# Attention scores between the last two experts, a separate buffer for the rotated memory, and other places for the late pieces

## The chip, the cores and the metric

One core of one Trainium2 chip runs the kernel. The metric is the device time of one execution in microseconds (us); lower is better. The core has four engines that compute, each with its own queue of instructions that it works through in order: PE (TensorE, matrix products into PSUM), DVE (VectorE), ACT (ScalarE) and POOL (GpSimd). SP (SyncE) only starts DMAs here. Engines wait for each other on semaphores.

## The reference, cut to what matters

The input is x of 8 batches x 512 tokens x 128 values, fp32. It goes through two layers of the same form:

```
xn = layernorm(x);  x = x + s(xn) * silu(g(xn))
layer 0: s = attention with 16 heads of 8 values
         g = 2 loops of a mixture of 8 experts (z + sum_e cw[t,e] * W2_e silu(W1_e rmsnorm(z))), hidden 256
layer 1: s = recurrent memory: mem_r, mem_i = cumsum(mag * x * cos|sin(phi)) / sqrt(cumsum(mag)),
             rotated by phi_q:  mr*cq + mi*sq,  mi*cq - mr*sq;  then layernorm over the four
             contexts, a gelu MLP, and + x
         g = mixture of 8 experts, top 2, relu squared, hidden 128
```

## The kernel before, in words

Everything is written out by hand. The program goes over the 8 batches. For one batch the work has two parts.

**The loop part.** 35 points, q = 0 to 34. At points 0 to 15 and 19 to 34 PE multiplies one of 16 chunks of the experts' first weights (`chunk`, fp32 as three products of split operands), ACT takes SiLU of it into a ring of six tiles (`hid`, L896), and at every second chunk PE multiplies an expert's second weights (`expert`, L621), ACT weights the result (`weighted`, L880, experts 0 to 5) and POOL adds it to z (`accumulate`, L975), or DVE does both (`shares`, L1416, experts 6 and 7). Points 16 to 18 are the turn from the first loop over the experts to the second: rms norm, transposition, router. The last chunk, c = 15 at point 34, is followed by `expert(1, 6)` and `expert(1, 7)`.

Between the chunks stand 32 `unit`s (points in the table `UNIT_AT`, in batch 0 `UNIT_FIRST`): PE computes attention scores of two heads into two of the four banks of `ps_s` (L637) and DVE reduces them to row maxima (`max_of`, L1391). Unit n waits for the maxima of unit n - 2. The maxima are negated, split in three bf16 pieces (`negated_maxima`), transposed on PE (`shift_rows`), copied by ACT to `mpt` (L894, first half, at the chunk c = 3 of loop 1) or by DVE (second half), and go by DMA into extra rows of the queries, so that the second scores come out with the maximum subtracted.

Between the chunks stand also the pieces of layer 1 of the batch before (`late(b - 1, q, ...)` on each engine): attention output, x1, `yn`, `yT`, the memory, the eight experts of layer 1 (`f`: first product, `relu`, `y`: second product, `w`: weighting, `mixed`: the sum on POOL), the statistics, `hidden`, `ga`, gelu, `mlp`, `out`. The tables `PE_AT`, `ACT_AT`, `DVE_AT` and `POOL_AT` give the point of each piece; inside a point the order is that of the code of `late`. After the last batch the same pieces run alone, at the points of the tables `..._LAST` (the tail).

**The attention part.** 16 steps v. `scores(v, pair)` (L705) computes the scores of two heads, ACT takes Exp (L912, 128x1024), and `values(v)` (L718) multiplies with V into `ps_u`. `scores(v + 1)` is issued ahead of `values(v)` and waits for the Exp of step v that frees the same banks of `ps_s`. `values(0)` also waits for the last `shares` of loop 1, since it writes the bank that expert 7 used. Behind `values(0)` stands the second `shift_rows`, and in later steps the transposition, projections and router of the next batch.

Banks of `ps_u` alternate over a written order (`x_order`): each chunk or expert waits until ACT or DVE has emptied the bank of the one two places ahead. For `expert(1, 0)`, at point 22, that one is `mpt`.

Of the memory: at `rot_a` DVE computes `turns = mem_i * sq` and `mem_i = mem_i * cq` in place. Since `squares` on ACT (L854, squares of mem_r and mem_i for the variance) reads mem_i, DVE waits for both squares ahead of the second product. `acc`, the running sum of the magnitudes, is last read by the reciprocal (`recip`, L1333).

Of the kernel before, what the change touches and what calls it, by code (L numbers as in the profile page):

```python
# [27 lines left out]
ALU = mybir.AluOpType  # L28
# [47 lines left out]
def build(nc, x, first, second, w1, w2, v1, v2, rows, out):  # L76
    ctx = ExitStack()
    with ctx:
# [53 lines left out]
        ctxt = work[:, 0:4, :]  # L132
# [244 lines left out]
        def _(e):  # L377
# [198 lines left out]
            for b in range(B):  # L576
# [48 lines left out]
                def unit(n):  # L625
# [67 lines left out]
                def scores(v, pair):  # L693
                    g, kt = v // NT, v % NT
                    if v == 0:
                        e.wait_ge(w.max_ok, of.max_ok + UNITS - 1 + pair)
                        e.wait_ge(w.early_shift, of.early_shift + 64)
                    else:
                        e.wait_ge(w.p_ok, of.p_ok + 2 * (v - 1) + pair + 1)
                    if g == 2 and kt == 0:  # L700
                        e.wait_ge(w.late_shift, of.late_shift + 64)
                    for a in range(2):
                        half, j = heads(g)[2 * pair + a]
                        rows_ = slice(64 * half, 64 * half + 64)
                        i = e.matmul(ps_s[:, 2 * pair + a, :], k_st[rows_, j, kt * P:(kt + 1) * P], q_st[rows_, j, :],  # L705
                                     start=True, stop=True)
                    i.then_inc(w.s2_ps, 1)
# [351 lines left out]
        def _(e):  # L1059
# [210 lines left out]
            def late(b, q, at):  # L1270
# [66 lines left out]
                if q == at["rot_a"]:  # L1337
                    e.wait_ge(w.sc_ok, d.sc_ok + 2)
                    e.wait_ge(w.mem_ok, d.mem_ok + 2)
                    tt(turns, mem_i, sq, ALU.mult)  # L1340
                    e.wait_ge(w.sq_ok, d.sq_ok + 2)
                    link(tt(mem_i, mem_i, cq, ALU.mult))
# [207 lines left out]
```

## Time and profile before

| | |
|---|---|
| median of 3 runs | 1236.42 us (1236.1 to 1237.84) |
| the profiled execution | 1238.01 us, its span 1235.9 us |
| busy share of the span | PE 90%, PE weight load 59%, DVE 70%, ACT 62%, POOL 33% |
| mean granted TensorE clock | 0.969 of full speed |
| DMA | 30.10 MB moved, mean 24 GB/s |
| one batch in the steady state | 147 us |

The profile is one execution with every instruction's start and duration. A busy PE may still be spaced out by short gaps, and durations of matmuls overlap a little. Rows in the section below give, for a stretch, the start and duration of a run of like instructions; the bracket at the end of a row is the idle time of that engine just before it, and who ended it. Batch n and batch n + 1 repeat each other to within 0.1 us from batch 2 on, 147 us apart.

### The profile page before, as it was taken

How to read it: one execution, taken by the hardware profiler on the slowest of the kernel's cores; microseconds unless marked ns; L12 is line 12 of the kernel's file. 1: busy time of each engine (PE TensorE's matmuls, PEld its weight loads, DVE VectorE, ACT ScalarE, POOL GpSimd, SP SyncE). 2: the span in 40 equal slices, each digit the busy share in tenths (PEclk: the TensorE clock that was granted, in tenths of full speed). 3: DMA queues.
4: the chain of work that ended last, by engine and by line, in shares of the span. 5: the costliest groups of instructions: out<-in, count | busy, mean ns of one | idle time of the engine just before them, and what ended most of it. 6: DMA issues, size and time to landing. Idle time of an engine off the chain costs nothing.

```text
span 1235.9 us, 19106 instructions
## 1 busy us (share of the span) xinstructions
PE 1115.4 (90%) x7002; PEld 728.1 (59%) x7002; DVE 859.7 (70%) x1903; ACT 770.7 (62%) x1450; POOL 406.1 (33%) x347
## 2 busy tenths in 40 slices
PE   5899998999989998999999999899998999899767
PEld 4664476735767266753667446674576726676246
DVE  8675598556986489764895668955698647975173
ACT  2547674576755866478654777557674586646753
POOL 3222153413443143521525115252244314251033
PEclk9999998999999999999989999899998999999978
DMA  5100200011000110002000020001100010000000
GB/s 210 36 2 16 75 1 3 1 40 59 1 2 10 54 36 1 3 11 72 17 1 3 11 88 1 3 1 37 62 1 2 9 53 30 1 3 11 1 1 9
DMA packets 21572, 30.10 MB, mean 24 GB/s; under 512 B 2628, under 2 KB 17349, under 8 KB 21221
## 3 DMA queue, kind: packets, MB, share of 16 engines
q1 hardware_dynamic: 21480, 28.89, 7.2%
q8 instruction: 56, 0.92, 0.3%
q14 instruction: 36, 0.29, 0.1%
HBM read 20.07 MB, written 8.81 MB: 23 GB/s over the span
## 4 chain that ended last, share of the span: by engine, by line
PE 67%; ACT 17%; DVE 11%; issue 3%; POOL 1%; ACTq 0%; POOLq 0%; DVEq 0%
PE ps_u L621 18%; ACT probs L912 9%; PE ps_u L718 6%; PE ps_u L416 5%; PE ps_s L637 4%; PE ps_u L417 4%; PE ps_s L705 4%; PE ps_u L420 4%; DVE smax L1391 3%; PE ps_m L381 2%; PE ps_y L557 2%; PE ps_m L557 2%; PE ps_y L511 1%; ACT part_y L880 1%; PE ps_m L511 1%
## 5 line engine op out<-in xcount | busy, mean ns | idle before, releaser
L1391 DVE TENSOR_REDUCE smax<-ps_s 128x2 f32<-128x1024 f32 x256 | 305.0, 1218 | 98.4 <-PE ps_s L637 97.5
L912 ACT ACTIVATE probs<-ps_s 128x1024 f32<-128x1024 f32 x256 | 244.5, 1025 | 46.4 <-PE ps_s L705 45.8
L621 PE MATMUL ps_u<-w_sb,hid 128*128 128x128 f32 x2048 | 251.0, 277 | 17.6 <-ACT hid L896 9.8
L621 PEld LDWEIGHTS ps_u<-w_sb,hid 128*128 128x128 f32 x2048 | 245.0, 192 | 37.1 <-ACT hid L896 19.5
L896 ACT ACTIVATE hid<-ps_u 128x512 f32<-128x512 f32 x256 | 151.4, 598 | 163.3 <-PE ps_u L420 162.0
L975 POOL TENSOR_TENSOR z<-z,part_y 128x512 f32<-128x512 f32 x96 | 124.9, 1301 | 226.2 <-ACT part_y L880 224.2
L880 ACT ACTIVATE part_y<-ps_u,cw 128x128 f32<-128x128 f32 x384 | 109.4, 370 | 93.9 <-PE ps_u L621 88.4
L718 PE MATMUL ps_u<-probs,v_aug 128*32 128x512 f32 x1024 | 136.4, 605 | 7.1 <-ACT probs L912 7.1
L416 PE MATMUL ps_u<-x_hi,w_hi 128*128 128x512 f32 x256 | 124.4, 486 | 9.7 <-ACT hid L896 5.9
L705 PE MATMUL ps_s<-q_st,k_st 64*128 64x512 bf16 x512 | 90.4, 385 | 24.2 <-ACT probs L912 21.8
L637 PE MATMUL ps_s<-k_st,q_st 64*128 64x512 bf16 x512 | 94.2, 403 | 13.9 <-DVE smax L1391 13.7
L420 PE MATMUL ps_u<-x_lo,w_hi 128*128 128x512 f32 x256 | 103.1, 403 | 0.8 <-DVE x_lo L1132 0.8
L417 PE MATMUL ps_u<-x_hi,w_lo 128*128 128x512 f32 x256 | 103.5, 404 | 0.0
L705 PEld LDWEIGHTS ps_s<-q_st,k_st 64*128 64x128 bf16 x512 | 21.3, 93 | 107.7 <-ACT probs L912 100.9
L416 PEld LDWEIGHTS ps_u<-x_hi,w_hi 128*128 128x128 f32 x256 | 49.5, 193 | 47.0 <-issue 24.9
L637 PEld LDWEIGHTS ps_s<-k_st,q_st 64*128 64x128 bf16 x512 | 20.1, 94 | 68.7 <-DVE smax L1391 33.0
L1022 POOL TENSOR_TENSOR mix<-mix,o_sb 128x512 f32<-128x512 f32 x24 | 33.9, 1413 | 71.7 <-ACT o_sb L849 71.6
L420 PEld LDWEIGHTS ps_u<-x_lo,w_hi 128*128 128x128 f32 x256 | 49.4, 193 | 13.0 <-DVE x_lo L1132 1.3
L1038 POOL COPY xin<-x_next 128x512 f32<-128x512 f32 x8 | 4.9, 609 | 157.5 <-DVE x L1282 157.5
L1264 DVE RECIPROCAL oden<-ps_m 128x16 f32<-128x16 f32 x32 | 8.2, 257 | 65.3 <-PE ps_m L381 65.3
L994 POOL TENSOR_TENSOR sp<-euler,sg 128x32 f32<-128x32 f32 x8 | 49.5, 6184 | 7.8 <-DVE sg L1296 7.8
L417 PEld LDWEIGHTS ps_u<-x_hi,w_lo 128*128 128x128 f32 x256 | 50.0, 195 | 2.7
(292 smaller groups left out, 1843.5 us busy)
## 6 DMA issues: line engine op xcount, KB each, us to landing
scr_q<-work SPq DMA_DIRECT2D x8, 384.0 KB, 2.8
scr_k<-work SPq DMA_DIRECT2D x8, 384.0 KB, 2.5
q_st<-scr_q SPq DMA_DIRECT2D x32, 96.0 KB
k_st<-scr_k SPq DMA_DIRECT2D x32, 96.0 KB
x_next<-in_x SPq DMA_DIRECT2D x8, 256.0 KB, 2.7
q_st<-scr_q SPq DMA_DIRECT2D x32, 64.0 KB
k_st<-scr_k SPq DMA_DIRECT2D x32, 64.0 KB
out<-outb SPq DMA_DIRECT2D x8, 256.0 KB, 2.7
```

The lines of the kernel that those rows point to most:

```text
L416: e.matmul(u, hi[:, cols], m_hi[:, :], start=True, stop=False)
L417: e.matmul(u, lo[:, cols], m_hi[:, :], start=False, stop=False)
L420: e.matmul(u, hi[:, cols], m_lo[:, :], start=False, stop=True).then_inc(done, 1)
L621: i = e.matmul(bank[:, t * P:(t + 1) * P], hid[:, m % RING, t * P:(t + 1) * P], w2_sb[:, m, :], start=c == 0, stop=c == 1)
L637: i = e.matmul(ps_s[:, 2 * (n % 2) + half, :], q_st[rows_, j, t * P:(t + 1) * P], k_st[rows_, j, :], start=True, stop=True)
L705: i = e.matmul(ps_s[:, 2 * pair + a, :], k_st[rows_, j, kt * P:(kt + 1) * P], q_st[rows_, j, :], start=True, stop=True)
L718: i = e.matmul(ps_u[32 * a:32 * a + 32, g % 2, :], v_aug[:, kt * H + HJ * half + j, :], probs[:, v % 2, a, :], start=kt == 0, stop=kt == N ...
L880: i = a(part_y[:, n % 2, t, :], bank[:, t * P:(t + 1) * P], ACT.Copy, scale=cw[:, t, ex:ex + 1])
L896: a(hid[:, c % RING, :], x_of("u", loop, c), ACT.Silu).then_inc(w.h_ok, 1)
L912: a(probs[:, v % 2, 2 * pair:2 * pair + 2, :], ps_s[:, 2 * pair:2 * pair + 2, :], ACT.Exp, scale=float(HD) ** -0.5).then_inc(w.p_ok, 1)
L975: e.tensor_tensor(z[:, :, :], z[:, :, :], part_y[:, n % 2], ALU.add).then_inc(w.za_ok, 1)
L1391: e.tensor_reduce(smax[:, t, first:first + 3:2], ps_s[:, bank:bank + 2, :], AX.X, ALU.max).then_inc(w.max_ok, 1)
```

## The change

Four kinds of edit.

1. `scores(0, 0)` and `scores(0, 1)` are no longer issued ahead of the attention steps but between `expert(1, 6)` and `expert(1, 7)`. This holds for all 8 batches. (The function is only moved up in the text.)
2. The rotated memory `mem_i * cq` goes to `acc` in place of `mem_i`, `rot_b` reads it there, and the wait for `squares` is gone.
3. Places in a batch (pieces of the batch before): ACT `squares` 21 to 18. PE `f[2]` 9 to 10, `f[7]` 18 to 19. DVE `wgt` 12 to 9, `recip` 12 to 14, `ga` 27 to 26. POOL `xin` 2 to 5, `c1` 8 to 5, `sigmoid` 5 to 6, `ynb` 30 to 27. Units 3 (6 to 5), 9 (12 to 13), 11 (13 to 14) and 23 (27 to 26).
4. Places in the tail: PE `hid[0]` 21 to 18. ACT `gate` 2 to 0, `yT` 4 to 5, `w` from (12, 13, 14, 14, 15, 18) to (11, 13, 13, 14, 14, 17). DVE `sg` 5 to 4, `wgt` 11 to 8, `mem_i` 16 to 14. (POOL `sum01` changes too, but is not run in the tail.)

```
                         if c == C0 - 1:
+                            if loop:
+                                scores(0, 0)
+                                scores(0, 1)
                             expert(loop, E0 - 1)
...
                 if more:
                     nx = per_batch[b + 1]
-                scores(0, 0)
-                scores(0, 1)
                 for v in range(4 * NT):
...
                     tt(turns, mem_i, sq, ALU.mult)
-                    e.wait_ge(w.sq_ok, d.sq_ok + 2)
-                    link(tt(mem_i, mem_i, cq, ALU.mult))
+                    link(tt(acc[:, :], mem_i, cq, ALU.mult))
                 if q == at["rot_b"]:
                     e.wait_ge(w.rot_in, d.rot_in + 2)
                     tt(ctxt[:, 2, :], wc, turns, ALU.add).then_inc(w.ri_ok, 1)
-                    tt(ctxt[:, 3, :], mem_i, ws[:, :], ALU.subtract).then_inc(w.ri_ok, 1)
+                    tt(ctxt[:, 3, :], acc[:, :], ws[:, :], ALU.subtract).then_inc(w.ri_ok, 1)
```

## Rows read from the trace of the kernel before

**Rows 1.** The chain that ended last, by engine, of the page.
```profile
PE 67%; ACT 17%; DVE 11%; issue 3%; POOL 1%; ACTq 0%; POOLq 0%; DVEq 0%
```

**Rows 2.** Waits over the whole span: engine, line, releaser, us in total, times, longest.
```profile
PE ps_u L621 <- ACT mpt L894: 7.5, 7, 1.1
```

**Rows 3.** Timeline of the end of batch 5's loop part: start us, us, engine, instruction.
```profile
836.89 3.73 PE L621 MATMUL ps_u<-w_sb,hid 128*128 128x128 f32 x32
...
837.71 1.28 ACT L912 ACT_TABLE_LOAD   x1
...
840.56 0.60 PE L705 MATMUL ps_s<-q_st,k_st 64*128 64x512 bf16 x4
840.67 1.12 DVE L1416 SCALAR_TENSOR_TENSOR z<-ps_u,cw,z 128x128 f32<-128x128 f32 x4 [0.46 <-PE ps_u L621]
840.99 3.77 ACT L912 ACTIVATE probs<-ps_s 128x1024 f32<-128x1024 f32 x4 [2.00 <-PE ps_s L705]
...
842.76 0.19 DVE L1403 TENSOR_TENSOR mp<-mrest,mp 128x32 bf16<-128x32 f32 x1
...
843.30 1.07 PE L718 MATMUL ps_u<-probs,v_aug 128*32 128x512 f32 x8
...
844.51 0.70 PE L705 MATMUL ps_s<-q_st,k_st 64*128 64x512 bf16 x4
```

**Rows 4.** Timeline of DVE, then ACT, then PE, in batch 6, points 17 to 22.
```profile
931.74 0.68 DVE L1336 SCALAR_TENSOR_TENSOR mem<-mem,inv 128x512 f32<-128x512 f32 x1
...
938.24 0.60 ACT L896 ACTIVATE hid<-ps_u 128x512 f32<-128x512 f32 x1 [4.88 <-PE ps_u L420]
...
943.08 1.17 ACT L854 ACTIVATE probs<-mem 128x512 f32<-128x512 f32 x2
944.12 0.56 ACT L894 COPY mpt<-ps_u 24x512 bf16<-24x512 bf16 x1
...
944.74 2.05 PE L621 MATMUL ps_u<-w_sb,hid 128*128 128x128 f32 x16 [1.07 <-ACT mpt L894]
```

**Rows 5.** Timeline of batch 6, points 13 and 14, ACT and PE.
```profile
916.46 1.16 ACT L849 ACTIVATE o_sb<-ps_m,cw 128x128 f32<-128x128 f32 x4
...
917.67 0.51 PE L416 MATMUL ps_m<-y_hi,v_hi 128*128 128x512 f32 x1
```

**Rows 6.** POOL and DVE side by side, batch 6 first, then the tail.
```profile
892.49 6.29 POOL L994 TENSOR_TENSOR sp<-euler,sg 128x32 f32<-128x32 f32 x1 [0.73 <-DVE sg L1296]
898.75 2.71 POOL L975 TENSOR_TENSOR z<-z,part_y 128x512 f32<-128x512 f32 x2
...
900.35 1.39 DVE L1073 TENSOR_SCALAR probs<-probs 128x512 f32<-128x512 f32 x1
...
1185.08 5.43 POOL L994 TENSOR_TENSOR sp<-euler,sg 128x32 f32<-128x32 f32 x1 [2.69 <-DVE sg L1296]
...
1188.41 0.43 DVE L1073 TENSOR_SCALAR probs<-probs 128x512 f32<-128x512 f32 x1
```

**Rows 7.** Timeline of batch 6, points 27 to 31, DVE and PE.
```profile
959.27 0.86 DVE L1082 BATCH_NORM_STATS2 bn_n<-x_next 128x6 f32<-128x128 f32 x4
...
973.99 2.35 DVE L1391 TENSOR_REDUCE smax<-ps_s 128x2 f32<-128x1024 f32 x2 [0.90 <-PE ps_s L637]
...
975.87 0.50 PE L416 MATMUL ps_u<-x_hi,w_hi 128*128 128x512 f32 x1 [0.68 <-ACT hid L896]
```

**Rows 8.** Timeline of the tail, PE and DVE.
```profile
1171.77 1.16 PE L471 MATMUL ps_y<-c_second,hT 128*128 128x128 f32 x8 [0.68 <-ACT hT L819]
...
1173.75 0.69 DVE L1281 TENSOR_TENSOR x<-ps_y,gate 128x512 f32<-128x512 f32 x1 [3.36 <-ACT gate L816]
...
1202.69 0.50 PE L416 MATMUL ps_s<-y_hi,v_hi 128*128 128x512 f32 x1 [1.64 <-ACT fr L838]
...
1204.47 3.65 PE L511 MATMUL ps_s<-v_sb,fr 128*128 128x128 f32 x16 [0.82 <-ACT hT L849]
...
1207.96 1.89 PE L521 MATMUL ps_u<-w1g,work 128*128 128x256 f32 x8
```

More of the change, by code:

```diff
@@ L262, in build @@
-        ACT_AT = dict(gate=0, hT=0, yT=4, tg=5, turns=15, sqrt=7, relu=(8, 9, 9, 11, 14, 15, 18, 19), w=(12, 13, 17, 18, 21, 22), squares=21, mix=25, gelu=29, gT=(31, 31))
-        ACT_LAST = dict(gate=2, hT=0, yT=4, tg=5, turns=14, sqrt=7, relu=(6, 8, 8, 10, 11, 14, 17, 18), w=(12, 13, 14, 14, 15, 18), squares=20, mix=28, gelu=29, gT=(30, 31))
-        DVE_AT = dict(sums=0, norm=0, x1=2, yn=3, split=3, sg=5, acc=5, phase=7, residue=9, rank=9, cw2=11, wgt=12, wc=12, mem_r=12, mem_i=17, recip=12, mem=17, rot_a=21, rot_b=22, share=(25, 25), var=26, ga=27, out=32)
@@ L265, in build @@
-        DVE_LAST = dict(sums=0, norm=0, x1=2, yn=3, split=3, sg=5, acc=4, phase=7, residue=9, rank=9, cw2=10, wgt=11, wc=12, mem_r=12, mem_i=16, recip=13, mem=17, rot_a=19, rot_b=26, share=(22, 22), var=26, ga=28, out=29)
-        POOL_AT = dict(scale=3, xin=2, c0=4, sigmoid=5, c1=8, rot=19, sum01=22, sumsq=21, sum23=22, mixed=(14, 15, 16, 19, 20), var=24, ynb=30)
-        POOL_LAST = dict(scale=3, xin=3, c0=4, sigmoid=5, c1=8, rot=19, sum01=22, sumsq=23, sum23=22, mixed=(14, 15, 16, 17, 18), var=23, ynb=24)
+        UNIT_AT = (2, 3, 3, 5, 7, 7, 8, 8, 10, 13, 13, 14, 15, 16, 18, 18, 18, 19, 20, 22, 23, 25, 26, 26, 28, 29, 30, 30, 31, 31, 32, 32)
@@ new lines, in build @@
+        PE_AT = dict(back=0, on=1, att=2, yT=5, mag=5, lg=5, ph=7, f=(7, 8, 10, 11, 13, 14, 17, 19), y=(11, 12, 15, 16, 19, 21, 22, 25), stats=26, hidden=(26, 28), gT=(30, 30), mlp=33)
+        PE_LAST = dict(back=0, on=1, att=4, yT=5, mag=5, lg=5, ph=6, f=(7, 8, 9, 11, 13, 14, 17, 19), y=(11, 12, 15, 16, 19, 21, 22, 23), stats=26, hidden=(26, 30), gT=(30, 30), mlp=32, cols=(21, 25, 25, 25), hid=(18, 23, 26, 29))
+        ACT_AT = dict(gate=0, hT=0, yT=4, tg=5, turns=15, sqrt=7, relu=(8, 9, 9, 11, 14, 15, 18, 19), w=(12, 13, 17, 18, 21, 22), squares=18, mix=25, gelu=29, gT=(31, 31))
@@ new lines, in build @@
+        ACT_LAST = dict(gate=0, hT=0, yT=5, tg=5, turns=14, sqrt=7, relu=(6, 8, 8, 10, 11, 14, 17, 18), w=(11, 13, 13, 14, 14, 17), squares=20, mix=28, gelu=29, gT=(30, 31))
+        DVE_AT = dict(sums=0, norm=0, x1=2, yn=3, split=3, sg=5, acc=5, phase=7, residue=9, rank=9, cw2=11, wgt=9, wc=12, mem_r=12, mem_i=17, recip=14, mem=17, rot_a=21, rot_b=22, share=(25, 25), var=26, ga=26, out=32)
+        DVE_LAST = dict(sums=0, norm=0, x1=2, yn=3, split=3, sg=4, acc=4, phase=7, residue=9, rank=9, cw2=10, wgt=8, wc=12, mem_r=12, mem_i=14, recip=13, mem=17, rot_a=19, rot_b=26, share=(22, 22), var=26, ga=28, out=29)
@@ L268, in build @@
+        POOL_AT = dict(scale=3, xin=5, c0=4, sigmoid=6, c1=5, rot=19, sum01=22, sumsq=21, sum23=22, mixed=(14, 15, 16, 19, 20), var=24, ynb=27)
+        POOL_LAST = dict(scale=3, xin=3, c0=4, sigmoid=5, c1=8, rot=19, sum01=21, sumsq=23, sum23=22, mixed=(14, 15, 16, 17, 18), var=23, ynb=24)
         UNIT_FIRST = (7, 7, 7, 7, 8, 8, 8, 9, 9, 11, 12, 13, 14, 16, 18, 18, 18, 19, 20, 22, 24, 25, 26, 27, 28, 29, 30, 31, 31, 32, 33, 33)
@@ L639, in unit, with scores @@
                     i.then_inc(w.s1_ps, 1)
+                def scores(v, pair):
+                    g, kt = v // NT, v % NT
+                    if v == 0:
+                        e.wait_ge(w.max_ok, of.max_ok + UNITS - 1 + pair)
+                        e.wait_ge(w.early_shift, of.early_shift + 64)
+                    else:
+                        e.wait_ge(w.p_ok, of.p_ok + 2 * (v - 1) + pair + 1)
+                    if g == 2 and kt == 0:
+                        e.wait_ge(w.late_shift, of.late_shift + 64)
+                    for a in range(2):
+                        half, j = heads(g)[2 * pair + a]
+                        rows_ = slice(64 * half, 64 * half + 64)
+                        i = e.matmul(ps_s[:, 2 * pair + a, :], k_st[rows_, j, kt * P:(kt + 1) * P], q_st[rows_, j, :],
+                                     start=True, stop=True)
+                    i.then_inc(w.s2_ps, 1)
                 def v_product():
@@ L670, in _ @@
                         if c == C0 - 1:
+                            if loop:
+                                scores(0, 0)
+                                scores(0, 1)
                             expert(loop, E0 - 1)
@@ L691, in _ @@
                         late(b - 1, q, PE_AT)
[L693 to L707, printed above, removed]
                 def values(v):
@@ L732, in _ @@
                     nx = per_batch[b + 1]
-                scores(0, 0)
-                scores(0, 1)
                 for v in range(4 * NT):
@@ L1340, in late @@
                     tt(turns, mem_i, sq, ALU.mult)
[L1341 to L1342 removed]
+                    link(tt(acc[:, :], mem_i, cq, ALU.mult))
                 if q == at["rot_b"]:
```

5 lines of the change are left out of this document (1 added, 4 removed).

## The prediction, on record before the changed kernel ran

> **What bounds the kernel now.** I read the page's chain of the work that ended last first. It lies on PE for 67% of the span, on ACT for 17%, on DVE for 11% [rows 1]: PE's order bounds the kernel, and time is to be had only where PE waits. The table of waits says who makes it wait; the stall that touches this change is the one of expert 0 of loop 1 on ACT's copy of `mpt`, 7.5 us in 7 waits, once in each batch that carries late pieces [rows 2]. Then I laid the timelines of the four engines side by side in one steady batch, at each place that the diff touches [rows 3 to 7], and in the tail [rows 8]. What the reader is to see in each: does PE stand idle there, and is the piece that moves what it waits for.
>
> **1. The first scores between experts 6 and 7.** Before, 32 expert matmuls run from 836.89, the four of the scores start at 840.56, and ACT, whose table has been loaded since 837.71 + 1.28 = 838.99, has waited 2.00 us when the first Exp starts at 840.99 [rows 3]. Half of the experts end near 838.85 (836.89 + 3.73 less the 0.16 by which matmul rows overlap, in half). The scores add at most 0.60, so two Exp's of some 0.95 each (3.77 for four) run from about 839.2 to 841.2 under expert 7, which now ends near 841.2 in place of 840.6. The scores of step 1 then find their banks free. So `values(0)` no longer waits for Exp. What is late next: it waits for DVE's z of expert 7. That takes 1.12 us from its start and has shifted with expert 7 by 0.55: 840.67 + 1.12 + 0.55 = 842.35, against 843.30 before, 0.95 us earlier. The next limit is behind it, the second `shift_rows`. Its input was ready at 842.76 + 0.19 = 842.95 [rows 3], hidden under `values(0)`; now it is ready at 843.5 and `values(0)` ends near 843.4, so there is no cover left and PE goes on at 843.5. With four short transpositions, some 0.4, the scores of step 2 start near 843.95, against 844.51, and ACT's Exp of step 2 gains as much. From there PE and ACT run the old pattern, shifted.
> Bounds: if the transpositions take no longer than the 0.15 or so between the end of `values(0)` and the scores today (843.30 + 1.07 to 844.51), the gain is 0.8; if they come as late behind their input as the scores do today (844.51 less 842.95, 1.55), the scores start at 845.05 and the edit loses 0.55. The first is nearer, since today's 1.55 is filled by `values(0)`. I take 0.55 per batch, 8 batches: **4.4 us**, bounds -4.4 and 6.4.
>
> **2. The squares, and the memory's buffer.** At point 21 ACT spends 943.08 to 944.12 on the two squares, directly ahead of the copy to `mpt`, and expert 0 starts after 1.07 us of idle PE, at 944.74 [rows 4]. At point 18 the squares stand in the idle 4.88 us ahead of the first SiLU of loop 1 (938.24) [rows 4]; DVE is done with the memory at 931.74 + 0.68 = 932.4 [rows 4], and ACT's weighting ahead of them, some 1.1 us, ends near 933.4, so they take 933.4 to 934.6 and stay covered until 938.2. Their price there is nothing; without the cover it would be 1.2. The copy then starts 1.04 earlier. PE's own queue is ready 1.07 earlier, so PE gains about 0.95 in each of 7 batches: **6.6 us**, bounds 0 (DVE, which runs through without a gap there, turns out to hold the next bank) and 7.5 [rows 2]. The new buffer removes a wait, not an instruction: in the batches the squares end ahead of DVE's turn, so it is worth 0 there; in the tail it frees DVE, but `rot_b` also needs POOL's two products, so I count it with part 5.
>
> **3. Units 9 and 11, f[2], f[7], wgt, recip.** Unit 9, some 0.4 on PE, stood ahead of expert 5; behind it, expert 5 ends 0.4 earlier, so ACT's weighting and then w[1] (916.46, 1.16) end earlier, and f[5], which waited for w[1] at 917.67, starts up to 0.4 earlier [rows 5]. Unit 11 fills what PE had idle there. DVE does the same work in other order (the reciprocal behind the three maxima in place of ahead). f[2] and f[7] only change sides with a chunk; PE's sum is the same. I take 0.25 in 7 batches: **1.8 us**, bounds 0 and 2.8.
>
> **4. POOL's pieces, ga, unit 23, unit 3.** None is on PE's path, if the covers hold. Unit 3 stands now ahead of the transposition of `yn`, which PE's next products wait for, and no longer ahead of chunk 7: 0.4 later, 0.4 less behind it, 0. `ga` at 26 puts DVE's wait for the second `hidden` ahead of the statistics of the next batch (0.86 and some 0.4 for what goes with them, 1.25 us), which now fall between `ga` and the maxima of point 28. DVE had 0.90 idle before the maxima of point 30, and PE 0.68 idle at point 31, waiting for ACT [rows 7]: 1.25 less 0.90 leaves 0.35, under the 0.68. Cost 0; 0.35 x 7 = 2.5 us if that cover is gone. POOL's `next_scale` then holds POOL's queue until about 971; the additions behind it are needed by ACT only after 976. `c1` and `xin` ahead of the power move POOL's 6.29 us power [rows 6] to about 895 or 897, and its end from 898.8 to 902 or 903.5; DVE needs it for the ranks, near 904.4.
> The rule to weigh here is about DVE and POOL. In the rows, DVE's L1073 takes 1.39 us beside POOL's additions, and 0.43 us in the tail in the middle of the power (1188.41 within 1185.08 to 1190.51) [rows 6]. So large POOL additions hold DVE up and the power does not; with the power moved over L1072 and L1073 DVE gains about 1 us, which no one waits for. The Trainium skill, page "SBUF — State Buffer", section "Who interferes with whom", says that a DVE instruction in a two-port mode and a GpSimd instruction exclude each other for the whole of an instruction; by that rule the phase work would stand until the power ends. The tail's row speaks against it for this power, though not for the additions.
>
> **5. The tail.** The gate's table load and SiLU go ahead of the hT copy, into idle ACT. The attention product ends at 1171.77 + 1.16 = 1172.93, and DVE, which waited for the gate, started at 1173.75: 0.8. `sg` ahead of the scan: 0.3. Then w[2] ahead of the turns, and hid[0] at 18. PE waited 1.64 (for relu 5) before f[7] at 1202.69 and 0.82 (for w[2]) before y[4] at 1204.47, and ran hid[0], 1.89, after it [rows 8]. Now hid[0] stands in the first wait, and w[2] is long done; relu 5 is about 1.1 later, behind w[2]. Followed through, y[4] starts where it did, and what comes after is 1.9 shorter, and waits less for w[5] and for the rotation, bounded by POOL's products. I take 2.2. Sum **3.3 us**, bounds 0.8 (only the gate) and 0.8 + 0.3 + 2.46 + 1.89 = 5.5.
>
> **Sum.** 4.4 + 6.6 + 1.8 + 3.3 = 16.1 us off the profiled execution's 1238.01, which lies 1.6 above the median of the runs; off 1236.42 it gives 1220.3. The terms of parts 1 and 3 rest on chains followed, of which something usually leaks, so I take 15.4: **1221.0 us**. What a measurement can tell from no change here is 0.2%, 2.5 us.
>
> **The rivals.** (a) The early scores give nothing: the transpositions come as late as z and `mp` make them. For: both now hang on expert 7, which moves 0.55 back. Against: 0.95 of slack at `values(0)`. 1221.0 + 4.4 = 1225.4. (b) The power holds DVE: L1072 and L1073 start at 902.5 in place of 899.4, the maxima of units 6 and 7 follow, unit 8 on PE waits 0.7 and ACT's relu 2 and SiLU behind it some 0.5; 0.5 to 1 us in 7 batches, 1224.5 to 1228. For: 1.39 against 0.43 for one instruction [rows 6]. Against: the tail's row. This is also what the Trainium skill's rule on that page would make of the time. (c) PE's stall at expert 0 is not ACT's but returns as a wait for a router or an addition: 1221.0 + 6.6 = 1227.6. (d) The other sign: the power ends too late. DVE waits for it in order, so each microsecond past 904.4 delays rank, cw2, w[0] and the weighting of expert 5. It eats 1 us of slack, and then costs one for one. To make the kernel slower by 2.5 us it must eat 18.5 us in 7 batches, 2.6 each: the power would end after 908. At 910 it gives 1221.0 + 7 x 4.6 = 1253. Against: its input is there at 894 and its own length is 6.29. (e) A stall of the same size forms elsewhere in each batch, for example unit 27 behind the statistics and ACT's gelu: within 2.5 of 1236.4.
>
> **How the numbers follow.** Forecast 0.64, its own range 1217 to 1224. (a) 0.12, (b) 0.08, (c) 0.07, (d) 0.04, (e) 0.05. Range 1216 to 1229: it holds the forecast, (a), (b) and (c), less their far ends. Faster by over 0.2%: 0.64 + 0.12 + 0.08 + 0.07 = 0.91, of which I give 0.02 away. Within: 0.06. Slower: 0.05.
>
> **What the profile after would show.** Part 1: Exp rows starting under expert 7, before the last `shares`; step 2's scores some 0.55 earlier against expert 6. Part 2: no wait of L621 on L894, `squares` within ACT's gap at point 18. Part 3: f[5] without its wait. Part 4: the power beside L1072 at 0.43 each; DVE's statistics behind `ga`; PE still waiting for ACT at point 31. Part 5: DVE's L1281 right behind the attention product, hid[0] ahead of f[7]. Wrong if a batch is not about 1.7 us shorter than 147.

## The result, and the profile after

The changed kernel takes 1229.12 us, median of 5 runs (1225.59 to 1229.57), against 1236.42 (1234.88 to 1237.84): ratio 0.9936, interval 0.992 to 0.9953, 7.3 us faster. The forecast was 1221.0, with 1216 to 1229 as its range: four of the five runs lie 0.1 to 0.6 above its upper end, the fifth inside. It held the way, and hardly the size. The profiled execution took 1229.21 with a span of 1227.1, 8.8 less than before; the other 1.5 between 7.3 and 8.8 is that before's profiled execution lay above its median. A little over half of the 15.4 that I took is missing.

The page's chain of the work that ended last has more of PE and less of the others than [rows 1]:

```profile
PE 72%; ACT 15%; DVE 9%; issue 3%; POOL 1%; ACTq 0%; DVEq 0%; POOLq 0%
```

In the table of waits the row of [rows 2], PE at expert 0 for ACT's copy of `mpt`, is gone. Two other rows moved, PE's wait for ACT's Exp ahead of the second scores and its wait for DVE's maxima ahead of a unit's scores. Before, then after:

```profile
PE ps_s L705 <- ACT probs L912: 21.8, 43, 0.9
PE ps_s L637 <- DVE smax L1391: 13.7, 12, 1.9
```

```profile
PE ps_s L653 <- ACT probs L913: 10.9, 27, 0.5
PE ps_s L637 <- DVE smax L1391: 19.9, 18, 1.9
```

The early scores took 10.9 us of waits for Exp away, 1.4 a batch, but part 1 is worth only 2.9 (below): behind the wait that goes stands the next one. The wait for the maxima grew by 6.2 and is now PE's largest.

To find out where the time went, I cut both PE timelines at the same instructions and took the distances between their starts, batch by batch. Ahead of expert 0 of loop 1 stands the transposition of `zs`, the normalized `z` that the second loop over the experts reads; the "front" of the tail is the stretch from the last values product to the first chunk of the tail, and what is "behind" runs from there to the end. Wherever the clock does not come in, the distances agree within some 0.02 us from batch to batch (but for one batch of the seven in the second row, 0.3 longer in both kernels, and one in the third, 0.16 longer), so a change of 0.1 can be read. Sums over seven batches:

| from, to | before | after | change |
|---|---|---|---|
| start, first values product (batch 0) | 106.84 | 104.22 | -2.6 |
| values product, chunk 0 of the next batch (x7) | 234.58 | 236.47 | +1.9 |
| chunk 0, transposition of `zs` (x7) | 368.61 | 367.46 | -1.2 |
| transposition of `zs`, expert 0 of loop 1 (x7) | 108.85 | 106.29 | -2.6 |
| expert 0, statistics, MLP (x7) | 256.02 | 255.70 | -0.3 |
| MLP, values product (x7) | 62.23 | 57.80 | -4.4 |
| last values product, chunk 0 of the tail | 49.01 | 48.18 | -0.8 |
| chunk 0 of the tail, end | 49.76 | 50.98 | +1.2 |

The rows of part 1 belong together, -4.4 and +1.9: 0.36 a batch. The large miss is the fourth row: part 2 was to take 6.6 out of it and took 2.6. The forecast's own sign of being wrong, a batch that is not about 1.7 us shorter than 147, came: from one values product to the next a batch takes 146.6 to 146.8 in five cases and only in two 145.1 and 145.3. (Before, it takes 146.9 to 147.0 from batch 3 on, but 147.6 from batch 2 to 3; that batches repeat within 0.1 holds from batch 3.)

**Part 1, the end of the loop part.** Timeline of PE, ACT and DVE of the kernel after, batch 6, the places of [rows 3]:

```profile
977.46 0.60 PE L653 MATMUL ps_s<-q_st,k_st 64*128 64x512 bf16 x4
977.99 2.05 PE L621 MATMUL ps_u<-w_sb,hid 128*128 128x128 f32 x16
...
981.35 1.07 PE L721 MATMUL ps_u<-probs,v_aug 128*32 128x512 f32 x8 [0.77 <-DVE z L1416]
982.52 0.38 PE L381 MATMUL ps_m<-ident_b,mp 128*24 128x128 bf16 x4
982.83 0.61 PE L653 MATMUL ps_s<-q_st,k_st 64*128 64x512 bf16 x4
...
977.89 1.94 ACT L913 ACTIVATE probs<-ps_s 128x1024 f32<-128x1024 f32 x2 [0.21 <-PE ps_s L653]
...
980.08 1.13 DVE L1416 SCALAR_TENSOR_TENSOR z<-ps_u,cw,z 128x128 f32<-128x128 f32 x4 [1.32 <-PE ps_u L621]
...
982.18 0.19 DVE L1403 TENSOR_TENSOR mp<-mrest,mp 128x32 bf16<-128x32 f32 x1
```

As forecast, the Exp's run under expert 7, `values(0)` waits for `z` of expert 7 alone, and behind it the second shift sets the scores of step 2. The transpositions start 982.52 - 982.37 = 0.15 behind `mp`, and the scores 0.31 behind those. Against the start of expert 6 (975.58 here, 836.89 in [rows 3]) step 2 begins at 7.25 in place of 7.62: 0.37 earlier, not 0.55. Expert 6 to the end of expert 7 grew from 3.67 to 4.40 (975.58 to 979.98, the next scores), 0.73 where I had put 0.55 for the four scores.

**Part 2 and the clock.** First the PE timeline before, batch 6, then after, batch 4, from the same instruction on (the eight short products of the logits):

```profile
931.21 1.67 PE L389 MATMUL ps_u<-c_first,xT 128*128 128x12 f32 x8 [0.18 <-ACT xT L901]
932.81 1.04 PE L637 MATMUL ps_s<-k_st,q_st 64*128 64x512 bf16 x4
934.74 0.61 PE L637 MATMUL ps_s<-k_st,q_st 64*128 64x512 bf16 x2 [0.90 <-DVE smax L1391]
935.28 0.79 PE L416 MATMUL ps_m<-y_hi,v_hi 128*128 128x512 f32 x1
...
938.49 1.16 PE L511 MATMUL ps_y<-v_sb,fr 128*128 128x128 f32 x8
```

```profile
632.29 1.03 PE L389 MATMUL ps_u<-c_first,xT 128*128 128x12 f32 x8 [0.18 <-ACT xT L902]
633.25 0.60 PE L637 MATMUL ps_s<-k_st,q_st 64*128 64x512 bf16 x4
635.75 0.61 PE L637 MATMUL ps_s<-k_st,q_st 64*128 64x512 bf16 x2 [1.89 <-DVE smax L1391]
636.28 0.79 PE L416 MATMUL ps_u<-x_hi,w_hi 128*128 128x512 f32 x1
...
639.85 1.91 PE L511 MATMUL ps_y<-v_sb,fr 128*128 128x128 f32 x8
```

The same instruction has two durations: the eight products of L389 1.67 or 1.03, the eight of L511 1.16 or 1.91, a chunk product 0.63 or 0.40. The windows view of the changed kernel names the reason, in its granted clock (the number behind POOL's; first number of a row: the stretch, then its length):

```profile
630.50:636.00 5.50, 3.43 (x21) 2.15 (x21) 5.43 (x10) 3.98 (x9) 1.48 (x2) 0.96 0.00 0
636.00:642.40 6.40, 6.40 (x20) 4.46 (x19) 6.06 (x20) 1.96 (x4) 2.25 (x2) 0.50 0.00 0
642.40:646.20 3.80, 3.76 (x23) 2.22 (x21) 3.49 (x15) 2.70 (x8) 0.44 (x1) 1.00 0.00 0
```

0.50 is the level of 1.2 GHz, 1.00 that of 2.4. In both kernels PE runs 6 to 7 us of most batches at 1.2 GHz here, some time behind its wait for `zs` (1.17 to 1.23). But in the batch shown of before, the stretch begins near 931.4, ahead of the wait for the maxima: the slower logits and units are done before DVE is, and PE's idle time there is 0.90 in place of 1.89. After, it begins in that idle time and lies whole on chunks and on L511. Over the seven batches the idle time ahead of unit 16 is 1.89, 1.89, 1.58, 1.21, 1.00, 0.90 and 0.90 before, and 1.89 in each after; that is 3.9 of the 6.2 by which the wait for the maxima grew (nearly all of the rest is the 0.39 of part 4). So the gain of about 1 was there, and 1.2 GHz on work that nothing hides took it back. ACT's side is as forecast: `squares` stand in its gap, at 634.32, and the copy to `mpt` starts at 645.54, behind `hT` and without the squares.

### The profile page after: what moved, and what is told of

Its sections match the earlier page's. It is cut to its first block, busy times and chain, and to the rows that moved or that the text cites. A ratio compares the mean times of both kernels' runs of the same rounds, so it can differ in the third digit from the quotient of the medians.

```text
span 1227.1 us, 19106 instructions
## 1 busy us (share of the span) xinstructions
PE 1117.4 (91%) x7002; PEld 729.6 (59%) x7002; DVE 860.2 (70%) x1903; ACT 773.7 (63%) x1450; POOL 409.9 (33%) x347
## 4 chain that ended last, share of the span: by engine, by line
PE 72%; ACT 15%; DVE 9%; issue 3%; POOL 1%; ACTq 0%; DVEq 0%; POOLq 0%
PE ps_u L621 18%; ACT probs L913 8%; PE ps_u L721 6%; PE ps_u L416 6%; PE ps_s L637 5%; PE ps_u L417 4%; PE ps_u L420 4%; PE ps_s L653 4%; PE ps_m L381 3%; PE ps_y L557 2%; PE ps_y L511 2%; PE ps_m L557 2%; DVE z L1416 2%; PE ps_m L511 2%; DVE smax L1391 2%
## 5 line engine op out<-in xcount | busy, mean ns | idle before, releaser
L976 POOL TENSOR_TENSOR z<-z,part_y 128x512 f32<-128x512 f32 x96 | 130.9, 1364 | 165.4 <-ACT part_y L881 164.4
L653 PE MATMUL ps_s<-q_st,k_st 64*128 64x512 bf16 x512 | 88.2, 384 | 13.2 <-ACT probs L913 10.9
L420 PEld LDWEIGHTS ps_u<-x_lo,w_hi 128*128 128x128 f32 x256 | 49.7, 194 | 12.7 <-DVE x_lo L1133 0.8
L721 PEld LDWEIGHTS ps_u<-probs,v_aug 128*32 128x32 f32 x1024 | 20.4, 107 | 58.3 <-issue 44.0
L1023 POOL TENSOR_TENSOR mix<-mix,o_sb 128x512 f32<-128x512 f32 x24 | 32.8, 1365 | 66.3 <-ACT o_sb L850 66.3
L1023 POOL TENSOR_TENSOR mix<-mix,hT 128x512 f32<-128x512 f32 x16 | 22.0, 1374 | 95.2 <-ACT hT L850 94.9
```

What stands on the lines that cost most here:

```text
L420: e.matmul(u, hi[:, cols], m_lo[:, :], start=False, stop=True).then_inc(done, 1)
L721: i = e.matmul(ps_u[32 * a:32 * a + 32, g % 2, :], v_aug[:, kt * H + HJ * half + j, :], probs[:, v % 2, a, :], start=kt == 0, stop=kt == N ...
L976: e.tensor_tensor(z[:, :, :], z[:, :, :], part_y[:, n % 2], ALU.add).then_inc(w.za_ok, 1)
```

## The experiments

A "fill" below is a group of products whose sums nobody reads; no kernel leaves out any of the work. All distances are of the profiled execution.

**Single parts.** Before with part 1 alone, with part 2 alone (and the buffer), and with the four tail tables of the change (and the buffer).

> The kernel before with the first scores between experts 6 and 7 and nothing else changed. Theory A (the trace after is the pattern: scores of step 2 start 0.37 us earlier, measured from expert 6): 8 x 0.37 = 3.0 us faster, 1233.4. Theory B (what I forecast, 0.55 per batch): 4.4 us, 1232.0. Rival C (the gain is given back at once, because z and the maxima hang on expert 7): no change. In the profile, the distance from mlp to values(0) falls from 8.89 to 8.26 in each batch under A and B, and the distance from values(0) to the next batch's chunk 0 grows by 0.26 under A, 0.1 under B, 0.6 under C.

> The kernel before with the memory's buffer and squares at 18 instead of 21, nothing else. Schedule theory (my forecast): the wait of expert 0 on the copy to mpt goes in all 7 batches, from the transposition of zs to expert 0 of loop 1 takes 14.4 us in each in place of 15.4, 6.6 us faster, 1229.8. Clock theory: the wait goes, and what decides is how many matmuls fall into the stretch in which TensorE runs at the lower of its two clock levels; that stretch begins and ends at other places from batch to batch, so the distance takes between 14.1 and 15.7, and the sum of the gain is 2 to 6 us.

> The kernel before with the memory's buffer and the four tables of the tail as in the changed kernel, batches unchanged. Schedule theory (my forecast): the tail is 3.3 us shorter. What the changed kernel's trace shows: 0.8 gained up to the first f product, 1.3 lost up to f[6] at the lower clock, nothing after. If that loss belongs to the tables, the whole is 0.4 us slower (within 0.5 of the kernel before, on 1236.4). If it was a chance of where the lower clock fell, this run gains 0.8 to 2.

```diff
  (scores only)
+ if loop:
+     scores(0, 0)
+     scores(0, 1)
  expert(loop, E0 - 1)
  (squares only)
- squares=21
+ squares=18
- link(tt(mem_i, mem_i, cq, ALU.mult))
+ link(tt(acc[:, :], mem_i, cq, ALU.mult))
  (tail only: hid[0] 21 to 18, gate 2 to 0, w (12, 13, 14, 14, 15, 18) to (11, 13, 13, 14, 14, 17), sg 5 to 4, wgt 11 to 8, mem_i 16 to 14, ...)
```

Measured against before (1236.55, 17 runs): scores only 1229.94, 0.9951 [0.9933, 0.9969]; squares only 1230.65, 0.9953 [0.9941, 0.9965]; tail only 1238.2, 1.0013 [1.0004, 1.0021]. Part 1 is worth the same 0.36 a batch as in the whole change (33.74 and 8.26, against 33.47 and 8.89); by its chain part 1 would give 3 us, and the rest of its 6.6 lies where its code is that of before, such as 45.09 from the tail's chunk 0 to the end in place of 49.76. Squares only came close to the forecast's 6.6: it took 5.9 off the distance to expert 0 (108.85 to 102.98), more than in the whole change. The new tail tables alone come out 1.6 slower by the medians, but by the distances of the tail they take 1.1 off its front and add 1.3 behind: 0.2. The same run shows how far the stretch to expert 0 moves though the tables of a batch are before's and the wait for `mpt` still stands: it took 104.82 in place of 108.85, with 1.89 of idle time ahead of unit 16 in six of its seven batches. So differences of a few us in this stretch cannot be laid to an edit as long as the clock is not held.

**The clock, by a fill.** The changed kernel with eight products ahead of unit 16, in the 1.89 in which PE waits for DVE; and the kernel before with the same.

> The changed kernel with eight products of weights, 0.23 us each, issued on TensorE ahead of unit 16 at point 18, in the 1.9 us in which it waits for DVE's maxima; their result is overwritten by chunk 0. Clock theory: the lower clock level follows that idle stretch and then covers chunk 0, f[7], y[4] and chunk 1; with the idle filled the level stays at 2.4 GHz, the distance from the transposition of zs to expert 0 is 14.2 us or less in all 7 batches (15.6 in five of them in the changed kernel), 7 us or more faster than the changed kernel, about 1221. Schedule theory (that distance is set by DVE's chain of maxima and router, whatever the clock): no change from the changed kernel, 1229, or up to 1 us slower.

> The kernel before with one thing more: eight products of w1_lo and w1_hi, whose sums nobody reads, on PE ahead of unit 16 in batches 1 to 7. Clock theory: PE keeps 2.4 GHz through the chunks behind them, so the stretch from the transposition of zs to expert 0 falls from 15.4 to 12.8 plus the wait for the copy to mpt, which is still there (about 1.0): 13.8, seven times, so 10 to 11 us faster, 1226. The share of part 2 is then what is left to the changed kernel with the same products, 1217.88. Rival, the chains of my forecast alone (DVE's maxima and the copy to mpt set this stretch, whatever PE's clock is): 15.3 as before, no change, 1236.

```diff
  if (UNIT_AT if b else UNIT_FIRST)[n] == q:
+     if b and n == 16:
+         for c2 in range(8):
+             e.matmul(x_of("u", 1, 0), w1_lo[:, c2 * P:(c2 + 1) * P], w1_hi[:, 0:S], start=True, stop=True)
      unit(n)
```

The changed kernel with the fill takes 1217.88, 0.9853 [0.983, 0.9876]: 11.2 us less than without it, for 56 products more. Its PE timeline, batch 4, beside that of after above:

```profile
630.78 0.60 PE L637 MATMUL ps_s<-k_st,q_st 64*128 64x512 bf16 x4
631.31 2.11 PE L710 MATMUL ps_u<-w_hi,w_lo 128*128 128x512 f32 x8
633.35 0.39 PE L637 MATMUL ps_s<-k_st,q_st 64*128 64x512 bf16 x2
633.67 0.51 PE L416 MATMUL ps_u<-x_hi,w_hi 128*128 128x512 f32 x1
...
635.69 1.05 PE L511 MATMUL ps_y<-v_sb,fr 128*128 128x128 f32 x8
```

The work behind unit 16 runs at 0.40 and 1.05 again, and the stretch is 12.76 in place of 15.6. In two of its seven batches it was 14.3: there the fill itself came out at 1.2 GHz (3.20 for the eight). Before with the fill takes 1232.07, 0.996 [0.9941, 0.998], in 12 runs that spread from 1225.89 to 1237.52, so 4 to 6 us and not the 10 expected (the kernel before, run beside it and beside all that follow here, had medians of 1237.93 and 1237.83). The profiled one, at 1225.89, has 13.80 in five batches as expected, 15.36 in one, and 16.85 in one where the fill took

```profile
342.63 3.78 PE L691 MATMUL ps_u<-w_hi,w_lo 128*128 128x512 f32 x8
```

A fill that is itself slow stands in PE's way. That the schedule alone sets this stretch, the rival, is out; that eight products there always hold the clock is out too.

**Parts 1 and 2 together, and the change with before's tail tables.**

> The kernel before with part 1 and part 2 together (the early scores, the squares at point 18, the memory's buffer) and no other place moved. By the terms that the two runs alone gave (0.9951 and 0.9953) it is 11 to 12 us faster than before, 1225. If the other moved places of the change are worth what I gave them (1.8 and 3.3), it is slower than the whole change; if their tail tables cost 1 us, as the tail alone showed, and the rest of them gains 1, it is equal to it, 1229 at most. Clock theory: the stretch from the transposition of zs to expert 0 is 15.3 to 15.5 in most batches, as with the squares alone, not 14.5.

> The changed kernel with the tail tables of the kernel before. Theory: the new tail tables gain 1 us ahead of chunk 0 of the tail and lose 1.3 behind it, since chunks 1 and 2 no longer pause for ACT there and chunks 3 and on do; so the stretch ahead is 49.0 in place of 48.2, what follows falls from 51.0 to 49.7, and the sum is the same within 1 us, 1228.7. Rival, by my forecast's part 5: 2 to 3 us slower, 1232.

```diff
  (scores and squares: the changed kernel, all tables of before but squares=18)
  (old tail: the changed kernel with PE_LAST, ACT_LAST, DVE_LAST and POOL_LAST of before)
```

Scores and squares: 1232.74 (12 runs, 1222.97 to 1237.17), 0.9951 [0.9928, 0.9974]. Their sum by the two runs alone would be 0.9904, outside the interval: together the two parts gave by the median no more time than either of them alone. Against scores only, part 2 took nothing off the distance to expert 0 (107.34, then 107.93), where it took 5.9 off before's. PE no longer waits for `mpt` in this kernel, and yet the distance to expert 0 is 15.3 to 15.5 in each batch, as before. One such batch:

```profile
783.87 0.61 PE L637 MATMUL ps_s<-k_st,q_st 64*128 64x512 bf16 x4
786.37 0.61 PE L637 MATMUL ps_s<-k_st,q_st 64*128 64x512 bf16 x2 [1.89 <-DVE smax L1391]
786.90 0.79 PE L416 MATMUL ps_m<-y_hi,v_hi 128*128 128x512 f32 x1
...
790.30 2.08 PE L511 MATMUL ps_y<-v_sb,fr 128*128 128x128 f32 x8
```

Squares only has code of the same kind there, and in its batch 3 unit 16, after the same idle time, took

```profile
492.65 0.39 PE L637 MATMUL ps_s<-k_st,q_st 64*128 64x512 bf16 x2 [1.89 <-DVE smax L1390]
```

with 12.7 for the stretch. So after part 2 a batch takes 12.7 to 15.7 between these marks, by the level of the clock. The old tail tables give 1230.82, 0.9948 [0.9931, 0.9965], by their interval not to be told from the change's 0.9936; front 49.28 and 49.6 behind, as the theory had it (49.0 and 49.7). On this kernel the new tables gain 1.7 by the medians, on before they lost 1.6; the distances of the tail say 0.3 and 0.2 lost in both, so the medians do not tell what the tables are worth.

**The clock held everywhere.** The same four kernels with fills at more places: eight products ahead of unit 16, four more warming products at the start, and in the tail 22, 8 and 6 ahead of the transposition of `yn`, chunk 3 and `y[2]`. The last kernel has the eight in batch 0 too and ten in place of six ahead of `y[2]`.

> The changed kernel with the eight products ahead of unit 16, four more warming products at the start, and in the tail such products into a free bank at three waits of PE: 22 ahead of the transposition of yn, 8 ahead of chunk 3 and 6 ahead of y[2]. Clock theory: the stretch to expert 0 is 12.8 in each batch, the tail behind its chunk 0 falls from 47.0 to about 44 or less since its chunks run at 0.40 in place of 0.63, and the start loses no time: 1212 to 1215. Rival (the extra products stand in PE's way and the waits in the tail end later by as much): 1217 to 1220.

> The kernel before with all the extra products of the changed kernel with fills (1206.1): eight ahead of unit 16, four more at the start, and in the tail 22, 8 and 6. It asks what the change is worth once PE keeps 2.4 GHz. Clock theory: by the distances of the two kernels with eight products the change is then worth 0.36 a batch for part 1, 13.80 less 12.77 = 1.03 for part 2, 0.18 for part 3 and 0.06 for unit 23, 1.63 x 7 = 11.4, and 1 to 3 in the tail: 1218 to 1221. Rival, that the change is worth no more than the 7.3 it showed: 1213 to 1214.

> Parts 1 and 2 alone, with the same extra products. The squares at point 18 give their whole 1.03 a batch now: the stretch to expert 0 is 12.8. What is missing against the changed kernel with them is part 3 and unit 23 (0.24 x 7 = 1.7) and the tail (front 1.1, behind it 0 to 2.2): 1209 to 1211. Rival, that the moved places matter for the stretch to expert 0: it stays above 13.5 in place of 12.8 and the time is 1214 or more.

> The changed kernel with the tail tables of before and the same extra products. With PE at 2.4 GHz through the tail, part 5 can be read as I followed it: front 1.1, and 2.2 behind chunk 0 for w[2] and hid[0], so 3.3 slower than with the new tables, 1209.4. Clock theory alone says only that the 1.3 that the new tables lost is gone: at least 1.1 slower, 1207.2.

> The changed kernel with the same extra products, the eight ahead of unit 16 in batch 0 too, and ten in place of six ahead of y[2] in the tail. In batch 0 chunks 0 to 2 and the units between them ran at 1.2 GHz after two waits of 0.87 and 1.11: nine chunk products at 0.63 in place of 0.40 and six pairs at 0.61 in place of 0.39, so up to 2 us less: 1204 to 1205. If that stretch is set by DVE's maxima, it gives nothing, 1206.

```diff
- WARM = 10
+ WARM = 14
  (and the eight ahead of unit 16, as in the fence above)
+ def fill(n):
+     for c in range(0 if more else n):
+         e.matmul(ps_u[:, 0, :], w1_lo[:, c % 8 * P:(c % 8 + 1) * P], w1_hi[:, 0:S], start=True, stop=True)
  if q == at["yT"]:
+     fill(22)
  if kind == "f" and q == at["f"][n]:
+     fill({3: 8}.get(n, 0))
  if kind == "y" and q == at["y"][n]:
+     fill({2: 6}.get(n, 0))
```

| kernel | us (range) | ratio | batch 0 | `zs` to expert 0, x7 | tail front | tail behind |
|---|---|---|---|---|---|---|
| before | 1236.42 | 1 | 106.84 | 108.85 | 49.01 | 49.76 |
| changed | 1229.12 | 0.9936 | 104.22 | 106.29 | 48.18 | 50.98 |
| before, fills | 1222.52 (1221.93-1224.01) | 0.9884 [0.987, 0.9899] | 106.79 | 96.72 | 47.44 | 49.34 |
| scores and squares, fills | 1212.37 (1211.78-1213.98) | 0.9803 [0.9788, 0.9817] | 109.90 | 89.43 | 48.55 | 44.91 |
| old tail, fills | 1209.35 (1207.59-1214.48) | 0.9786 [0.9764, 0.9808] | 107.41 | 89.37 | 48.00 | 44.88 |
| changed, fills | 1206.1 (1203.51-1208.4) | 0.9747 [0.9725, 0.9768] | 107.01 | 89.38 | 46.57 | 44.67 |
| changed, fills in batch 0 too | 1206.27 (1203.63-1210.15) | 0.9754 [0.9732, 0.9775] | 104.54 | 89.36 | 45.57 | 44.60 |

In the kernels with these fills each batch is the same: 13.80 to 13.83 where the wait for `mpt` stands, 12.75 to 12.79 where it doesn't. All 35 batches of the five profiled executions kept 2.4 GHz here, against 10 of 14 in the two kernels that have the same eight products and no others; why, no run shows. What it was before, in batch 4 of before with fills, is that wait, at 2.4 GHz throughout:

```profile
643.42 2.05 PE L630 MATMUL ps_u<-w_sb,hid 128*128 128x128 f32 x16 [1.08 <-ACT mpt L907]
```

The change is worth 16 us with the fills (1222.52 to 1206.1), twice what it is without; the rival (7.3 again) is out. But not all of the 16 is the change: before with fills still has 49.34 behind chunk 0 of the tail, where the two kernels with the same tail tables have 44.9; its chunks 0 to 2 there and two stretches behind them ran at 1.2 GHz. Less these 4.4, some 12 are left. A batch takes 145.5 in before with fills and 143.8 in the changed kernel with them, 1.6 less: what the forecast said of a batch holds once the clock is held. The stretch to expert 0 with parts 1 and 2 alone is 12.8, so the moved places play no part in it. The old tail with fills is 3.2 slower than the new, as the term of my part 5 (3.3) has it, yet by the distances only 1.7: 1.4 in front and 0.3 behind. Nor is the 1.4 clean: the last kernel, with the same tables and fill in front, has 45.57 there, 1.0 less than the changed kernel with fills. For scores and squares, 6.3 slower than the change where I expected 3 to 5, 2.9 lies in batch 0. The fill in batch 0 took 2.5 off its profiled batch 0, whose unit 16 and chunks ran at 0.39 and 0.40, but its median is that of the kernel without it: inconclusive. That profiled execution (1203.63, mean granted clock 0.999) stood at 2.4 GHz from 100 to 1190 us. The last two are 2.5% below before and, by the ratios, 1.9% below the changed kernel, for about 100 extra products.

## Why the forecast was right in sign and too large in size

Two steps failed, one of part 2 (it held PE's durations for given) and the last of part 5 (it let a wait for ACT go that only moved); the term of part 1 was mis-sized.

**Part 1: 4.4, measured 2.9.** The mechanism was right in each step. The term was mis-sized by what four scores cost PE between two experts, 0.73 and not 0.55, which delays `z` and so the second shift. 0.36 x 8 = 2.9. The optimistic bound (0.8 a batch) failed on 0.15 + 0.31 between `mp` and the scores; the rival that the scores give nothing did not come.

**Part 2: 6.6, worth 7.3 at 2.4 GHz, 2.6 in the measured kernel.** The step that failed: "PE's own queue is ready 1.07 earlier, so PE gains about 0.95 in each of 7 batches". It holds if the work ahead of expert 0 keeps its durations. With the clock held, 96.72 - 89.38 = 7.3, or 1.05 a batch. That it is part 2 alone shows in scores and squares with fills, 89.43. In the kernels as they are, 1.2 GHz costs this stretch 108.85 - 96.72 = 12.1 us before and 106.29 - 89.38 = 16.9 after: 4.8 us of the gain went there, since in before part of the slow work stood in PE's idle time and in after it doesn't. Rival (c), a wait for a router or an addition in its place, would have given about this time, but no such wait came: PE works through the stretch, at 1.2 GHz. What I had not looked at is what PE's products take there and the idle time ahead of unit 16. Why the slow stretch begins later in after was not settled. Counted from `zs` it begins 4.4, 6.6, 2.9, 2.4, 2.2, 2.0 and 1.9 us behind in the batches of before, and 4.7 to 5.2 in six of after, 6.9 in one. Squares only and scores and squares have nearly the same instructions there and differ (12.7 to 15.5 a batch against 15.3 to 15.5), and tail only differs from before with the same tables. So that 1.2 GHz took the gain is shown by the fills; that it would do so in each kernel that drops this wait is not.

**Part 3: 1.8, measured 1.2 to 1.3** (0.17 to 0.18 a batch). Chunk f[5], which waited for w[1], starts at once. Timeline of PE after, batch 6, against [rows 5]; no bracket, no wait:

```profile
910.52 0.50 PE L416 MATMUL ps_m<-y_hi,v_hi 128*128 128x512 f32 x1
```

**Part 4: 0, measured a gain of 0.3** (0.05 a batch between expert 0 and MLP). The rule about DVE beside POOL came out as the tail's row had it and not as the rule. POOL and DVE of after, batch 6:

```profile
889.62 5.44 POOL L995 TENSOR_TENSOR sp<-euler,sg 128x32 f32<-128x32 f32 x1
...
892.59 0.43 DVE L1073 TENSOR_SCALAR probs<-probs 128x512 f32<-128x512 f32 x1
893.05 0.43 DVE L1074 TENSOR_SCALAR probs<-probs 128x512 f32<-128x512 f32 x1
```

0.43 in the middle of the power, in all seven batches, where [rows 6] had 1.39 beside an addition, as each of before's seven has: rival (b) is out, and so is (d), since the power ended 25.3 behind chunk 0 of its batch (895.06 - 869.80), which is 902 in the time of [rows 6], as forecast, and before DVE needed it. The Trainium skill, page "SBUF — State Buffer", section "Who interferes with whom", says that when DVE is in a two-port mode, whichever of the two engines issues first holds the shared ports for its whole instruction and blocks the other. By that rule both would have waited to the end of the power; they did not (whether L1073 runs in such a mode, no run here shows). The forecast overlooked the other end of the move: with `c1` earlier, DVE's scan (L1300, now L1301) stands beside a product and an addition of POOL in place of the power, and takes 1.64 in place of 1.21. For `ga` the cover held. DVE goes from the statistics to the maxima without a gap, and PE stands at the unit for 0.39:

```profile
962.54 0.86 DVE L1083 BATCH_NORM_STATS2 bn_n<-x_next 128x6 f32<-128x128 f32 x4
963.43 0.38 DVE L1086 BATCH_NORM_AGGREGATE mv_n<-bn_n 128x2 f32<-128x6 f32 x4
963.73 4.58 DVE L1391 TENSOR_REDUCE smax<-ps_s 128x2 f32<-128x1024 f32 x4
...
966.11 0.39 PE L637 MATMUL ps_s<-k_st,q_st 64*128 64x512 bf16 x2 [0.39 <-DVE smax L1391]
...
967.64 0.50 PE L416 MATMUL ps_u<-x_hi,w_hi 128*128 128x512 f32 x1
```

One sign failed: PE's 0.68 at point 31 for ACT [rows 7] is no longer there, since PE waits for the maxima just ahead of it instead. PE stands 0.39 + 0.12 there in place of 0.68.

**Part 5: 3.3; in front 1.1 as forecast, behind chunk 0 a loss of 1.2 in place of a gain of 2.2.** The front: DVE's L1282 starts at 1164.04, right behind the attention product (1162.85 and 1.16), and the distance is 48.18 where the kernels with part 1 and the old tables have 49.28: 1.1, the 0.8 and 0.3 of the text. Behind it, PE of after against [rows 8]:

```profile
1182.26 0.80 PE L416 MATMUL ps_s<-y_hi,v_hi 128*128 128x512 f32 x1 [2.22 <-ACT fr L839]
...
1189.49 2.16 PE L511 MATMUL ps_s<-v_sb,fr 128*128 128x128 f32 x16 [1.77 <-ACT mix L850]
...
1192.19 1.89 PE L521 MATMUL ps_u<-w1g,work 128*128 128x256 f32 x8
1195.41 0.50 PE L416 MATMUL ps_s<-y_hi,v_hi 128*128 128x512 f32 x1 [1.33 <-ACT fr L839]
1196.21 2.12 PE L511 MATMUL ps_s<-v_sb,fr 128*128 128x128 f32 x16
...
1201.83 1.78 PE L511 MATMUL ps_s<-v_sb,fr 128*128 128x128 f32 x8 [0.82 <-ACT fr L841]
```

`hid[0]` does stand ahead of f[7], and y[4] no longer waits. But f[7] still waits 1.33 behind it, and the second half of y[5] waits 0.82 for a relu that was not late before: ACT has the same work to do and stood idle for only 0.53 between 1188.22 and 1204.11 (0.28 and 0.25), so PE only waits for it at other places. From `y[2]` to the end it takes 37.6 in place of 37.7 (1227.1 - 1189.49, 1235.9 - 1198.20), and with fills 32.6 in place of 32.8. The term of 2.2 is 0.1 to 0.3: "waits less for w[5] and for the rotation" was the step without a row. The 1.3 lost from chunk 0 to `y[2]` (12.06 to 13.37) is the clock again. Before, chunks 1 and 2 ran at 1.2 GHz and PE then waited for ACT anyway; after, they ran at 2.4, PE waited 2.22, and chunk 3 and the products behind it ran at 1.2, on the path. With fills the two are 12.03 (old tail) and 12.05.

**The sum.** Worth of the schedule at 2.4 GHz: 2.9 + 7.3 + 1.3 + 0.3 + 1.1 + 0.2 = 13.1, against 16.1 forecast. Less 4.8 at expert 0 and 1.4 in the tail (1.2 lost against 0.2 gained), 6.9. The span shrank by 8.8; of batch 0's 2.6 part 1 explains 0.6. The other 2.0 is no term of the forecast and came by luck, since the same first batch with the same instructions took 108.56 in another kernel. The two make 8.9. The range reached as far as it did by rival (c), a wait that did not come; that the time fell near its end is luck too.

Two slips in the prediction's sums change nothing: 836.89 and half of (3.73 less 0.16) is 838.68, and the 838.85 that it uses is right with the 0.16 added (expert 6 alone takes 1.95 in the rows of after); and from 1221.0 to 2.5 above 1236.42 it is 17.9 and not 18.5.

## What to carry to other kernels

- Before you count a removed wait as gain, ask at which clock the work around it runs, and what of the slow work stands in idle time now. A wait of PE that DVE or ACT set hides slow products; take it away and the slow products are on the path.
- Look for one instruction with two durations (here L511 at 1.05 to 1.16 and at 1.9 to 2.1) early: it shows the clock without any other view. The 1.2 GHz stretches were worth more here than the whole change, and most of them were bought back by products that nobody reads in waits that stood anyway (1229.12 to 1206.1).
- Where an engine has no gap, as ACT has hardly any in the tail, moving a piece to fill another engine's wait moves the wait, not the end.
- To see what a schedule is worth apart from the clock, compare both kernels with the clock held: the batch's 1.6 us could be read only so.

## What the runs showed of the hardware

- PE fell to 1.2 GHz with little idle time: what it had stood ahead of the stretch shown of after was 1.17, 0.18 and 1.89. Eight products in the 1.89 kept it at 2.4 in 10 of 14 batches, and in 35 of 35 of the kernels with fills at more places. Eight that ran at 1.2 GHz wholly or in part took 3.0 to 3.8 us in place of 2.1.
- DVE's L1073 (128x512) takes 0.43 alone or beside POOL's power over 128x32, and 1.39 beside an addition over 128x512.
- Where the stretches at 1.2 GHz lie differs between kernels that have the same instructions in the part compared: batch 0 took 104.22 in the changed kernel and 108.56 in the one whose only edit is a fill in later batches, and the tail behind chunk 0 45.09 or 49.76 with the same tables. It differs between executions of one kernel too: the 12 runs of scores and squares have mean granted clocks of 0.964 to 0.976 and times of 1237.17 to 1222.97. The Trainium skill, page "TensorE: Matmul & The Clock Gate", section "Part 1: The HAM clock gate (the "warmup" mystery)", says that the number of slow matmuls at the start of one kernel varies by run; the runs agree, here for its middle and its end. It follows that a single profiled execution cannot tell 2 us from nothing in such a stretch, while the distances elsewhere tell 0.1.
- With fills, the clock is not only higher (0.992 against 0.972 in the spans' mean) but the batches are equal: 12.75 to 12.78 in all seven.
